# Output scales of an FFN, and the centring and scales of its last batch, moved from GpSimd to VectorE in two-tensor forms

## The edit

The output scale of every batch is made on VectorE, from the pre-multiplied `su_out`, right after its inverse scale; GpSimd's two operations for it are gone. VectorE centres the last batch itself, ahead of its maximum, and waits for GpSimd's inverse deviation only. The scales of `scales` are written as scalar_tensor_tensor with a tensor of ones in place of tensor_scalar.

```diff
--- before.py
+++ after.py
142.91 2.34 POOL -128,6 +128,7 142.91 2.34 POOL
         wuT = sb("wuT", [P, KB, I], BF16)
         wdT = sb("wdT", [P, IB, H], BF16)
         sg_gate = sb("sg_gate", [P, B], F32)
+        su_out = sb("su_out", [P, B], F32)
         su_up = sb("su_up", [P, B], F32)
         su_sq = sb("su_sq", [P, B], F32)
         su_eps = sb("su_eps", [P, B], F32)
142.91 2.34 POOL -464,7 +465,8 142.91 2.34 POOL
                     round_w(W_ROUND[t, i])
                 for b in on(RES_STEP, t, i):
                     norm2_scale(b)
-                    centre_x1(b)
+                    if b != L:
+                        centre_x1(b)
 
             g.memset(k_st[:, :, :, :, :].rearrange("p a b c d -> p (a b c d)").bitcast(F32), 0.0).then_inc(bufs, 1)
             g.memset(q_st[:, :, :, :, :].rearrange("p a b c d -> p (a b c d)").bitcast(F32), 0.0).then_inc(bufs, 1)
142.91 2.34 POOL -498,11 +500,6 142.91 2.34 POOL
                 after(g.tensor_tensor(s(1), s(0), neg_half[:, 0:1], ALU.pow))
 
                 g.tensor_scalar(s(7), s(0), s(1), su_eps[:, n:n + 1], ALU.mult, ALU.mult).then_inc(ps_ready, 1)
-                after(g.tensor_tensor(s(2), su_up[:, n:n + 1], s(1), ALU.mult))
-
-            def scale_out(n):
-                pool.wait_ge(sh_ready, n + 1)
-                g.tensor_scalar(sm[:, n, 6:7], sm[:, n, 5:6], sm[:, n, 2:3], wmean[:, 2:3], ALU.mult, ALU.mult).then_inc(out_scale, 1)
 
             for n in PERIODS:
                 if n < B:
142.91 2.34 POOL -510,14 +507,11 142.91 2.34 POOL
                     power(n)
                 for t, i in tail(n):
                     step(t, i)
-                if 0 <= n - 1 < L:
-                    scale_out(n - 1)
                 if n - 2 == L:
                     pool.wait_ge(sh_ready, B)
                     pool.wait_ge(ht_full, L - 1)
                     g.tensor_scalar(hy[:, L % 2, HALF:I], hw[:, L % 2, HALF:I], sm[:, L, 4:5], ROUND + CODE,
                                     ALU.mult, ALU.add).then_inc(hy_done, 1)
-                    scale_out(L)
 
         @block.scalar
         def _(act):
142.91 2.34 POOL -763,7 +757,14 142.91 2.34 POOL
                 v.bn_aggr(mv2[:, b, :], bn2[:, b, :]).then_inc(stats2, 1)
 
             def x_scale(b):
-                dve.wait_ge(y_ready, b + 1)
+                if b == L:
+
+                    dve.wait_ge(rs2_ready, b + 1)
+                    dve.wait_ge(xy_ready, b - 1)
+                    after(v.scalar_tensor_tensor(xn2[:, b % 2, :], X1[:, b, :], mv2[:, b, 0:1],
+                                                 rs2[:, b:b + 1].to_broadcast([P, H]), ALU.subtract, ALU.mult))
+                else:
+                    dve.wait_ge(y_ready, b + 1)
                 after(v.tensor_reduce(amx[:, b:b + 1], xn2[:, b % 2, :], AX_X, ALU.max, apply_absolute_value=True))
                 after(v.tensor_scalar(sx[:, b:b + 1], amx[:, b:b + 1], QEPS, 1.0 / QP, ALU.max, ALU.mult))
                 v.reciprocal(rsx[:, b:b + 1], sx[:, b:b + 1]).then_inc(sx_ready, 1)
142.91 2.34 POOL -836,11 +837,13 142.91 2.34 POOL
                 step(t, i)
 
             def scales(b0, b1):
-                v.tensor_scalar(sg_gate[:, b0:b1], sx[:, b0:b1], wmean[:, 0:1], None, ALU.mult).then_inc(sg_ready, 1)
-                after(v.tensor_scalar(su_up[:, b0:b1], sx[:, b0:b1], wmean[:, 1:2], None, ALU.mult))
+                one = ones_f[:, b0:b1]
+                v.scalar_tensor_tensor(sg_gate[:, b0:b1], sx[:, b0:b1], wmean[:, 0:1], one, ALU.mult, ALU.mult).then_inc(sg_ready, 1)
+                after(v.scalar_tensor_tensor(su_up[:, b0:b1], sx[:, b0:b1], wmean[:, 1:2], one, ALU.mult, ALU.mult))
                 after(v.scalar_tensor_tensor(su_sq[:, b0:b1], su_up[:, b0:b1], 1.0 / I, su_up[:, b0:b1], ALU.mult, ALU.mult))
+                v.scalar_tensor_tensor(su_out[:, b0:b1], su_up[:, b0:b1], wmean[:, 2:3], one, ALU.mult, ALU.mult)
                 after(v.reciprocal(su_eps[:, b0:b1], su_up[:, b0:b1]))
-                after(v.tensor_scalar(su_eps[:, b0:b1], su_eps[:, b0:b1], QEPS, None, ALU.mult))
+                after(v.scalar_tensor_tensor(su_eps[:, b0:b1], su_eps[:, b0:b1], QEPS, one, ALU.mult, ALU.mult))
 
             def gate_up(n):
                 if n >= 2:
142.91 2.34 POOL -885,6 +888,7 142.91 2.34 POOL
                 dve.wait_ge(ps_ready, n + 1)
                 after(v.tensor_scalar(s(5), hmx[:, n:n + 1], s(7), 1.0 / QP, ALU.max, ALU.mult))
                 v.reciprocal(s(4), s(5)).then_inc(sh_ready, 1)
+                v.tensor_scalar(s(6), s(5), s(1), su_out[:, n:n + 1], ALU.mult, ALU.mult).then_inc(out_scale, 1)
 
             scales(0, B - 2)
             for n in PERIODS:
```

## The computation

```python
def activation_quant(x, num_bits=8):
    s = qp / jnp.clip(jnp.max(jnp.abs(xf), axis=-1, keepdims=True), EPS, None)
    return (jnp.clip(jnp.round(xf * s), qn, qp) / s).astype(x.dtype)
...
def weight_quant(w):
    s = 1.0 / jnp.clip(jnp.mean(jnp.abs(wf)), EPS, None)
    return (jnp.clip(jnp.round(wf * s), -1.0, 1.0) / s).astype(w.dtype)
...
h = jax.nn.silu(bit_linear(x, w_gate)) * bit_linear(x, w_up)
h = rms_norm(h, ln_weight)
return bit_linear(h, w_down)
...
x = x + _L0_xattn_ref(_layernorm(x, axis=-1), ctx_2048, ...)
x = x + _L0_ffn_ref(_layernorm(x, axis=-1), ...)
```

## Baseline

| | |
|---|---|
| median of three runs | 168.83 us |
| the profiled execution: its time, its span | 169.56 us, 167.7 us |
| TensorE (PE) busy | 137.7 us, 82% |
| VectorE (DVE) busy | 111.9 us, 67% |
| ScalarE (ACT) busy | 97.2 us, 58% |
| GpSimd (POOL) busy | 99.8 us, 60% |
| share of the chain that ended last | PE 50%, POOL 18%, DVE 10% |

### Profiler output for the unedited kernel

One profiled execution on the slowest core, in us unless ns is written; L12 is line 12 of the kernel. 1 busy time (PEld: TensorE's weight loads), 2 busy tenths in 40 slices (PEclk: granted clock), 3 DMA queues, 4 the chain that ended last, 5 costly groups with the idle time before them and its releaser, 6 DMA issues.

```text
span 167.7 us, 2644 instructions
## 1 busy us (share of the span) xinstructions
PE 137.7 (82%) x808; PEld 66.7 (40%) x808; DVE 111.9 (67%) x249; ACT 97.2 (58%) x159; POOL 99.8 (60%) x195
## 2 busy tenths in 40 slices
PE   5887645899999999999999999987985877299363
PEld 1653431362352552643643523333222444055252
DVE  6558564666576585685685675747548892999972
ACT  3050373173596866865735756616886885568850
POOL 7249940906927759659158150414478998949970
PEclk9999698589999999999999999999999999659999
DMA  4999970000000000000000000000000001000002
GB/s 176 275 353 412 419 274 7 16 9 2 12 4 8 16 0 6 12 4 10 8 0 13 8 2 0 2 2 6 0 0 2 0 0 35 0 31 31 31 32 96
DMA packets 7214, 9.70 MB, mean 58 GB/s; under 512 B 3233, under 2 KB 6049, under 8 KB 6817
## 3 DMA queue, kind: packets, MB, share of 16 engines
q1 hardware_dynamic: 6336, 5.48, 10.3%
q10 hardware_dynamic: 864, 4.06, 6.0%
HBM read 7.96 MB, written 1.05 MB: 54 GB/s over the span
## 4 chain that ended last, share of the span: by engine, by line
PE 50%; POOL 18%; DVE 10%; DMA 8%; issue 6%; ACT 4%; SPq 2%; POOLq 0%; DVEq 0%; ACTq 0%
PE ps_pv L1036 8%; POOL wu_raw L492 8%; PE ps_max L1000 7%; PE ps_max L1001 6%; DMA KZ<-kS 5%; PE ps_exp L1016 4%; PE ps_b L983 3%; PE ps_a L929 3%; DMA bias_bc<-in_biases 3%; PE ps_exp L1021 3%; PE ps_exp L1024 3%; PE ps_a L943 2%; POOL sm L498 2%; DVE wg_raw L852 2%; PE ps_a L921 2%
## 5 line engine op out<-in xcount | busy, mean ns | idle before, releaser
L743 DVE TENSOR_REDUCE mx<-ps_max 128x4 f32<-128x512 f32 x64 | 43.4, 684 | 29.9 <-PE ps_max L1001 29.5
L548 ACT ACTIVATE PT<-ps_exp 128x512 f32<-128x512 f32 x60 | 32.4, 592 | 18.9 <-PE ps_exp L1021 12.2
L1000 PE MATMUL ps_max<-mask_q,id_b 128*128 128x512 bf16 x64 | 25.9, 404 | 4.8 <-DMA KZ<-kS 4.1
L1001 PE MATMUL ps_max<-KZ,QA 128*128 128x512 f16 x64 | 25.7, 401 | 0.0
L492 POOL TENSOR_TENSOR wu_raw<-wg_raw,lnw_bc 128x1024 f32<-128x1024 f32 (+1 forms) x8 | 17.7, 2215 | 2.6 <-DVE wg_raw L852 2.6
L1036 PE MATMUL ps_pv<-PT,KV 128*32 128x512 f32 x128 | 17.0, 605 | 0.1
L421 POOL TENSOR_SCALAR var<-mv 128x1 f32<-128x1 f32 x8 | 1.8, 230 | 20.8 <-DVE mv L763 20.7
L852 DVE TENSOR_TENSOR wg_raw<-ps_exp,sil 128x1024 f32<-128x1024 f32 (+1 forms) x10 | 9.9, 1007 | 4.8 <-ACT sil L631 4.4
L1116 PE MATMUL ps_max<-wgT,xqT 128*128 128x512 bf16 x32 | 9.0, 408 | 4.6 <-ACT sil L631 4.6
L1000 PEld LDWEIGHTS ps_max<-mask_q,id_b 128*128 128x128 bf16 x64 | 6.7, 105 | 14.3 <-issue 7.6
L636 ACT ACTIVATE junk<-wg_raw 128x1024 bf16<-128x1024 f32 x8 | 8.5, 1057 | 4.9 <-DVE wg_raw L852 4.9
(11 more groups left out here) (153 smaller groups left out, 290.0 us busy)
## 6 DMA issues: line engine op xcount, KB each, us to landing
wg_raw<-in_wg ACTq DMA_DIRECT2D x1, 1024.0 KB, 7.6
wu_raw<-in_wu ACTq DMA_DIRECT2D x1, 1024.0 KB, 10.5
wd_raw<-in_wd ACTq DMA_DIRECT2D x1, 1024.0 KB, 12.6
out<-Y SPq DMA_DIRECT2D x8, 128.0 KB, 1.7
CT<-in_cT SPq DMA_DIRECT2D x1, 768.0 KB, 6.9
XT<-in_xT SPq DMA_DIRECT2D x1, 768.0 KB, 8.7
X<-in_x SPq DMA_DIRECT2D x1, 768.0 KB, 12.9
lnw_bc<-in_lnw ACTq DMA_DIRECT2D x1, 512.0 KB, 13.4
```

The lines of the kernel that those rows point to most:

```text
L548: a.activation(PT[:, e % 8, :], exp_home(e // 8, e % 8 // 2)[:, e % 2, :], ACT.Exp, scale=SC).then_inc(exp_done, 1)
L743: v.reduce_max(mx[:, b % 2, :, pl], ps_max[:, n % 2, :].rearrange("p (j k) -> p j k", j=NJ), AX_X).then_inc(max_read, 1)
L1000: mm(dst, id_b[:, :], mask_q[:, b, :].unsqueeze(1).to_broadcast([P, NJ, P]), start=True, stop=False)
L1001: mm(dst, QA[:, b % NBUF, pl, :], KZ[:, b % NBUF, pl // NR, :, :].rearrange("p j k -> p (j k)"), start=False, stop=True).then_inc(max_full, 1)
```

## Timing with the edit

The edit cost 1.8% of the run time.

The changed kernel took 171.56 us (median of four runs, 171.18 to 172.64) against 168.9 us (median of four), a ratio of 1.018 with a 95% interval of 1.013 to 1.023: slower, where 165.9 us was forecast. Beside a second set of runs of the kernel before, on another occasion, it was slower again: 170.73 against 169.54 us in the median, ratio 1.012 (1.006 to 1.019). Medians are over all runs of a kernel, while ratios and intervals come from its fast runs alone, so a ratio need not be the quotient of two medians (here 1.016 and 1.007).

The account below looks back on a forecast made before the run. GpSimd was taken to bound the kernel from about 127 us, VectorE from batch 5's gate product. Gains 1.8 + 1.6 - 0.3 (added operations) - 0.6 + 0.4 = 2.9 us gave 165.9 us, between 164.8 and 167.3.

Parts of the forecast that it names:

- GpSimd is what the others wait for, its period is 0.6 us too long, and it sheds about 1 us by the last batch's inverse deviation: From about 127 us GpSimd paces the others; losing two small operations saves about 1.0 us by the last inverse deviation.
- VectorE centres the last batch in 0.45 us, and its scales start 1.8 us earlier: Last batch: centring on VectorE (0.45 us) replaces GpSimd's 1.24 us and VectorE's 2.75 us idle; scales about 1.8 us earlier.
- The two-number gate scale is blocked by GpSimd's product, and the two-tensor form is not: VectorE's gate scale, 1.81 us until GpSimd's product ends, would run unblocked in two-tensor form: another 1.6 us gained.
- The gate product of batch 5 starts 3.1 us earlier: The gate product at 148.03 us in the kernel before would start at 145, about 3.1 us earlier.
- From there VectorE sets the pace, 4.2 us a period: After that gate product VectorE's 3.96 us period grows 0.2 us in each of three periods, about 0.6 us lost.
- GpSimd is no longer late for the last batch, worth 0.4 us: At the last batch GpSimd, late again in the kernel before, would be on time: some 0.4 us gained.
- The way named for a slower outcome: From the FFN on, ScalarE and VectorE already pace; eight scales (1.6 us) and centring add: about 170.3 us; slower, chance 0.04.

## Afterwards

### Why the prediction was wrong

The forecast was 165.9 us, 2.9 us faster; the kernel became slower, by 1.8% in the first comparison and 1.2% in the second.

The main cause is that GpSimd, relieved of its small operations, starts its products sooner and at moments at which VectorE has instructions with two inputs in SBUF to run, and one engine's instruction then waits out the other's. VectorE's centring took 2.57 us beside GpSimd's product and 0.48 us when that product was made to wait; its weight product of the last half batch took 1.69 us beside GpSimd's and 0.69 us when that one was made to wait. The second collision leaves TensorE idle for 3.56 us instead of 2.40, and in both traces of the changed kernel its granted clock then stood at 0.5 (1.2 GHz of its two levels) to the end, which costs 2.3 us of the last 6.0. With both collisions and the idle stretch taken away, by two waits of GpSimd and twelve idle-time matmuls, and all work of the change kept, the kernel took 166.59 us against 169.54 us for the kernel before, ratio 0.980 (0.972 to 0.988). With the last collision alone undone the kernel was level with the one before, ratio 0.996 (0.987 to 1.005).

Counted from the gate product of batch 4 to the last result the traces have 26.5 us before and 30.1 us after. Of the 3.6 us, 0.5 had come up by the last batch's gate product, 0.7 from there to its scale, and 2.3 from the scale to the result.

Step by step:

- *GpSimd is what the others wait for, its period is 0.6 us too long, and it sheds about 1 us by the last batch's inverse deviation.* Right for GpSimd itself: its products followed each other by 3.91 instead of 4.34 us (0.4 less, not 0.6), and the inverse deviation was ready 1.4 us after the gate product of batch 4 instead of 2.6. Wrong as to what the others wait for: from the FFN's first gate product to that of batch 4 VectorE took 16.82 us in both kernels.
- *VectorE centres the last batch in 0.45 us, and its scales start 1.8 us earlier.* Right for the instruction by itself (0.48 us) and wrong in its place: GpSimd was free to start its product at once, did so 0.07 us earlier, and held the centring for 2.57 us. Counted from the gate product of batch 4 the scales started after 4.77 us, against 4.69 before. The step priced an instruction by its size alone and did not ask what GpSimd would be doing beside it. With the output scale's move alone, centring still on GpSimd, the next gate product came only 0.15 us later, and the one after it 1.6 us earlier.
- *The two-number gate scale is blocked by GpSimd's product, and the two-tensor form is not.* The first half was read rightly from the trace. The second was a guess with no row behind it, and false: where GpSimd's product ran beside it the two-tensor form took 1.57 us (centring back on GpSimd) and 1.77 us (product held back until the centring was done, in two kernels), against 1.89 us for the old form. It took 0.20 us in the changed kernel because the centring had already waited for the product to end. What the long instructions share, but for one, is that they read two tensors from SBUF: in the kernel before, a result that adds a PSUM tensor to an SBUF one took its usual 0.48 us in the middle of a product of GpSimd. The Trainium skill says this in "SBUF — State Buffer", section "Who interferes with whom": a VectorE instruction with two SBUF inputs contends with a GpSimd instruction that reads SBUF, and the one that is first holds the port to its end; one with a single SBUF input stays clear of it only outside VectorE's two-port modes. The trace agrees for two inputs, down to the order: 0.13 us decided who waited at the end. The exception is the old gate scale, which reads one tensor and was held for 1.89 us all the same; whether it ran in such a mode no run shows.
- *The gate product of batch 5 starts 3.1 us earlier.* It was 1.3 us earlier by the common event (8.0 against 9.3 us). In the kernel before VectorE had waited for GpSimd twice, idle until the centring was done and then in the gate scale for the product; in the changed kernel it waited once, in its own centring, and the gate scale ended 1.6 us earlier.
- *From there VectorE sets the pace, 4.2 us a period.* Wrong. The next period took 5.7 us, because TensorE was at half clock from 145 to 151 us, as it had been in the kernel before, and its four groups of matmuls took 1.87, 1.91, 1.06 and 1.85 us. VectorE waited for them twice, 0.95 and 0.66 us, and the lead was gone. In the kernel before the same half clock made VectorE wait for nothing there, since it came later than the matmuls. Where only GpSimd's product had been made to wait for the centring the clock was back by 145 us and the period took 3.9 us; with the other two edits besides it fell later, and the period took 4.7 us.
- *GpSimd is no longer late for the last batch, worth 0.4 us.* It was early, by so much that it came 0.13 us ahead of VectorE's own product and made that 1.0 us longer. In the kernel before VectorE had been first, and it was GpSimd's next small operation that waited: 0.80 us instead of 0.34.
- *The clock at the end* was in no term. It is the largest one: 5.97 us from the last scale to the last result, against 3.63 before, and 3.65 with the clock held by extra matmuls.
- *The way named for a slower outcome*, that ScalarE and VectorE already set the pace, so that the scales (1.6 us) and the centring come on top and the blocking only moves elsewhere, was put at 170.3 us; its own terms, 1.6 and 0.45 on 168.8, make 170.9. Two of its parts came true: GpSimd's waits were slack up to batch 4, and the blocking moved. That its price lies near the measured time is luck all the same, as it charges the added work: with all of that work kept the kernel took 1.7% less than before by the medians.

What stays open: how often the kernel before loses the clock at the end. Its one trace keeps it, but the mean granted clock of its runs varied from 0.934 to 0.969, and with only the last collision removed the one trace, of the slowest run, lost it after an idle stretch of 2.57 us, little more than the 2.40 us of before. That may be why the measured difference was 1.2 us in the second comparison and 2.7 in the first by the medians, where both traces of the changed kernel are 3.6 us behind. The twelve matmuls were not tried in the kernel before, so part of the gain over it may be theirs. The share of the three causes in the measured time was not separated beyond their sizes in the traces.

### What to carry to other kernels

Before work moves between VectorE and GpSimd, list VectorE's instructions that read two tensors from SBUF, with any that a trace shows held already, and lay GpSimd's new timetable beside them: an instruction that is freed to start earlier can take the port ahead of the one that the chain needs, and a wait of 0.7 us on the less urgent engine shortened the other's centring by 2.1 us here. But look at what comes next in its place: the two-number scale was then the one to be held, for 1.77 us, and only 0.5 us reached the next gate product. Small operations suffer as much as large ones, since they wait for the whole instruction on the other side.

A lead of one engine is worth only what the next one can follow. Look up the granted clock of the stretch into which the work will move, and of the end: matmuls off the path at half clock come onto it as soon as the rest gets faster.

### What the runs showed of the hardware that was not expected

- The blocking goes both ways. GpSimd's operation on one number per partition took 0.80 us instead of 0.34 beside VectorE's product of two SBUF tensors, and another took 0.57 instead of 0.26 in the changed kernel.
- A VectorE tensor_scalar on two numbers per partition waited 1.89 us beside GpSimd's product, while tensor_scalar instructions on one number took 0.21 us inside one (at 154.38 us in the kernel before, product from 153.67 to 156.02). Why these differ was not tried.
- The stretch from batch 4's gate product to the last scale repeated to within 0.1 us between two executions of the changed kernel (24.08 and 24.02 us), while the start of the FFN moved by up to 4.4 us between kernels that do the same work until then (its first gate product at 118.68 us in one and at 123.07 us in another), with the granted clock falling in the loading stretch at different places.
